# Latent attention's products paired, a feature map folded into its weights, and the order of a turn changed, in a six-layer kernel

### Which function is being tuned?

```python
# third layer: latent attention, 16 heads of 16, LAT = 64
kv_d, q_d = x @ kv_d_w, x @ q_d_w                    # x is rmsnorm(x, ln1_w)
k = concat([kv_d @ k_u_w, rope(x @ rope_k_w)])       # per head 8 plain, 8 rotated
q = concat([q_d @ q_u_w, rope(q_d @ rope_q_w)])
v = kv_d @ v_u_w
out = softmax(causal(q @ k.T / 4)) @ v @ o_w
# ... then h = x + out, and router logits rmsnorm(h, ln2_w) @ router_w + router_b

# fourth layer: 16 heads of 16
def feature_map(x):                                  # of q and of k, per head
    y = x * gamma + beta
    y = y - mean(y)
    return y * rsqrt(mean(y ** 2) + 1e-5)
attn = causal((feature_map(q) / 4 @ feature_map(k).T) ** 2)
o = (attn @ v) / (sum(attn) + 1e-5) @ Wo.T
```

### What does the change do?

- Third layer: products with the latents (`latT`) use the 64 rows of the half that they need, the lower half and the upper half of the rows by turns, in place of all 128 rows with zeros; the products of the keys with `xT` are a function of their own (`keys`), ahead of the maxima's transposes. Keys, plain and rotated, share one bank and the queries another.
- Third layer: the root-mean-square norm and the scaling go two turns ahead (`far`), and the transposes of `after` move ahead of `weighted`. The output's transposes go ahead of `scores_t`, behind the mask's four products (`causal_t`, cut out of `scores_t`). The logits of the first router, their product and their sum, are done a turn later (`older`).
- Layers one and two: the last step of the layer norm (`x_out`) goes behind `maxima`. The scaling of the queries (`q_stat`) goes from ScalarE to VectorE, behind `o_t`.
- Fourth layer: `gamma` and the subtraction of the mean are put into the weights of q and k once (`centred`, in six turns of the second layer, and the same for `beta`), and the feature map's first part is one addition. `qkv` is cut into `qk` and `v`, with `v` behind `outputs`. The transposes of the input go two turns ahead, and in a turn the whole map of `after` stands on VectorE ahead of the masking of `now`. On ScalarE `weigh(before, 1)` is first in a turn, `y` second and `map_square` third.

VectorE: the rotation, the feature map and its folding, and the order of a turn.

```diff
-                for s, tb, cc, dst in ((1, t1, C_SIN, rope2), (0, t0, C_COS, rope1)):
-                    wait(dve, ph, "qk_ps" if s == 0 else "rot_ps", i, 1)
-                    dve.tensor_tensor(dst[:, :, :], tb, CONST[:, cc:cc + P].unsqueeze(1).to_broadcast([P, 2 * KC, P]),
-                                      ALU.mult).then_inc(sems["rope_a" if s == 0 else "rope_b"], 1)
-
+                both = CONST[:, C_COS:C_COS + 2 * P].rearrange("p (w t) -> p w t", w=2).unsqueeze(2).to_broadcast([P, 2, KC, P])
+
+                def rotated(bank, dst, s_in, s_out_):
+                    wait(dve, ph, s_in, i, 1)
+                    dve.tensor_tensor(dst[:, :, :].rearrange("p (w c) t -> p w c t", w=2),
+                                      bank.rearrange("p (w c) t -> p w c t", w=2), both, ALU.mult).then_inc(sems[s_out_], 1)
+                rotated(t0, rope1, "k_ps", "rope_a")
+                rotated(t1, rope2, "q_ps", "rope_b")
                 wait(dve, ph, "rope_a", i, 1)
                 wait(dve, ph, "rope_b", i, 1)
...
                 if part == 0:
                     wait(dve, ph, "qk_ps", i, 1)
                     wait(dve, ph, "fm_q", i)
                     wait(dve, ph, "yt_ps", i)
-                    dve.tensor_tensor(fm1[:, :, :], src, g(0), ALU.mult).then_inc(sems["fm_g"], 1)
-                    wait(dve, ph, "fm_g", i, 1)
-                    dve.tensor_tensor(fm2[:, :, :], fm1[:, :, :], g(1), ALU.add).then_inc(sems["fm_b"], 1)
-                    wait(dve, ph, "fm_b", i, 1)
-                    dve.tensor_reduce(fms[:, 0, :], fm2[:, :, :], AX_X, ALU.add).then_inc(sems["fm_s"], 1)
-                    wait(dve, ph, "fm_s", i, 1)
-                    dve.scalar_tensor_tensor(fm1[:, :, :], in0=per_head(0), scalar=-1.0 / HD, in1=fm2[:, :, :],
-                                             op0=ALU.mult, op1=ALU.add).then_inc(sems["fm_c"], 1)
+                    dve.tensor_tensor(fm1[:, :, :], src, per_dim(1), ALU.add).then_inc(sems["fm_c"], 1)
...
+            def centred(step):
+
+                k = step // 3
+                w = W["w1_qk"][:, 512 * k:512 * k + 512].rearrange("p (h d) -> p h d", d=HD)
+                if step == 0:
+                    dve.wait_ge(s_row, 16 * len(ROWS))
+                    dve.wait_ge(s_w["e"], NW["e"])
+                    dve.tensor_reduce(rec[:, 0:1], R["gb"][:, HD:2 * HD], AX_X, ALU.add).then_inc(s_beta, 1)
+                    dve.wait_ge(s_beta, 1)
+                    dve.scalar_tensor_tensor(R["gb"][:, HD:2 * HD], in0=rec[:, 0:1].to_broadcast([P, HD]), scalar=-1.0 / HD,
+                                             in1=R["gb"][:, HD:2 * HD], op0=ALU.mult, op1=ALU.add).then_inc(s_beta, 1)
+                if step % 3 == 0:
+                    dve.tensor_tensor(fm1[:, :, :], w, per_dim(0), ALU.mult).then_inc(s_gain, 1)
+                if step % 3 == 1:
+                    dve.wait_ge(s_gain, k + 1)
+                    dve.tensor_reduce(fms[:, 0, :], fm1[:, :, :], AX_X, ALU.add).then_inc(s_sum, 1)
+                if step % 3 == 2:
+                    dve.wait_ge(s_sum, k + 1)
+                    dve.scalar_tensor_tensor(w, in0=per_head(0), scalar=-1.0 / HD, in1=fm1[:, :, :],
+                                             op0=ALU.mult, op1=ALU.add).then_inc(s_fold, 1)
...
-            def turn(now, before, after, old):
-                if old and "x_out" in old[0].fires:
-                    x_out(*old)
-                if ATTN1 in [t_[0] for t_ in (now, before, after) if t_]:
+            def turn(now, before, after, old, far, older):
+                if ATTN1 in [t_[0] for t_ in (now, before, after, far) if t_]:
                     if after:
                         feature_map(*after, 0)
+                    if old:
+                        x_out(*old)
+                    if after:
+                        feature_map(*after, 1)
                     if before:
                         divided(*before)
+                    if after:
+                        feature_map(*after, 2)
                     if now:
                         masked(*now, 0)
-                    if after:
-                        feature_map(*after, 1)
-                        feature_map(*after, 2)
-                    if now:
                         masked(*now, 1)
                     if before:
                         d2(*before)
                     return
-                if after:
-                    a0(*after)
                 if now:
                     maxima(*now)
+                if before and router(older):
+                    logits(*router(older))
+                if old and "x_out" in old[0].fires:
+                    x_out(*old)
+                if now:
                     maxima_t(*now)
                 if before:
                     divided(*before)
                 if after and after[0] is MLA0:
                     rope(*after)
+                if far and far[0] is MLA0:
+                    a0(*far)
                 if before and before[0] is not XATTN0:
                     o_t(*before)
+                if after and after[0] is ATTN0:
+                    q_stat(*after)
                 if router(old):
                     bits(*router(old))
                 if before:
                     d2(*before)
-                if router(old):
+                if router(old) and not now:
                     logits(*router(old))
                 if after and after[0] is XATTN0:
                     reference_features(*after)
+                if now and now[0] is XATTN0 and now[1] < 3 * KC:
+                    centred(now[1])
```

```diff
                 if ph is MLA0:
-                    kx, up = wv("wm_kx"), wv("wm_up", 3)
-                    free0(ph, i)
+                    up = wv("wm_up", 3)
+                    wait(pe, ph, "lat_sb", i, 1)
                     wait(pe, ph, "rope_b", i)
                     wait(pe, XATTN0, "x_ref", NB)
                     wait(pe, ROUTE0, "lg_sb", i - 3)
-                    columns(t1, KC, wv("wm_kr"), lambda k: xT[:, k, :])
-                    wait(pe, ph, "lat_sb", i, 1)
-                    for c_ in range(KC):
-                        ins = mm(t1[:, c_, :], W["wm_qr"][:, c_ * P:c_ * P + P], latT[:, :])
-                    ins.then_inc(sems["rot_ps"], 1)
                     for c_ in range(KC):
                         cs = slice(c_ * P, c_ * P + P)
+                        ins = mm(t0[:, c_, :], up[LO, 0, cs], latT[LO, :], start=False, stop=c_ == KC - 1, skip_group_check=True)
+                        mm(t1[:, KC + c_, :], W["wm_qr"][HI, cs], latT[HI, :])
+                    ins.then_inc(sems["k_ps"], 1)
+                    mm(M[:, 256:512], latT[LO, :], up[LO, 2, :]).then_inc(sems["v_ps"], 1)
+                    for c_ in range(KC):
+                        ins = mm(t1[:, c_, :], up[HI, 1, c_ * P:c_ * P + P], latT[HI, :])
+                    ins.then_inc(sems["q_ps"], 1)
+
+            def keys(ph, i):
+
+                if ph is not MLA0:
+                    return
+                free0(ph, i)
+                for part, w in enumerate((wv("wm_kx"), wv("wm_kr"))):
+                    for c_ in range(KC):
                         for k in range(KC):
-                            mm(t0[:, KC + c_, :], kx[:, k, cs], xT[:, k, :], start=(k == 0), stop=False)
-                        mm(t0[:, KC + c_, :], up[:, 0, cs], latT[:, :], start=False)
-                        ins = mm(t0[:, c_, :], up[:, 1, cs], latT[:, :])
-                    ins.then_inc(sems["qk_ps"], 1)
+                            mm(t0[:, KC * part + c_, :], w[:, k, c_ * P:c_ * P + P], xT[:, k, :],
+                               start=(part == c_ == k == 0), stop=False, skip_group_check=True)
...
-            def maps(now, before, after):
-
-                if after:
-                    a0(*after)
+            def maps(now, before, after, far):
+
                 if now:
                     y(*now)
                 if after:
-                    qkv(*after)
+                    qk(*after)
                 if before:
                     weighted(*before)
                 if now:
                     scores_of(*now)
                 if before:
                     outputs(*before)
+                if after:
+                    v(*after)
+                if before:
                     o_t(*before)
+                if far:
+                    a0(*far)
+                if before:
                     project(*before)
 
-            def turn(now, before, after, old):
-                if ATTN1 in [t_[0] for t_ in (now, before, after) if t_]:
-                    maps(now, before, after)
+            def turn(now, before, after, old, far, older):
+                if ATTN1 in [t_[0] for t_ in (now, before, after, far) if t_]:
+                    maps(now, before, after, far)
                     return
-                rt, late = router(old), after and after[0] is MLA0
+                rt = router(old)
                 if now:
```

(81 more changed lines are left out.)

26 lines of the change are left out of this document (8 added, 18 removed).

### Where does the old version spend its time?

One profiled execution on the slowest core, in us unless ns is written; L12 is line 12 of the kernel. 1 busy time (PEld: TensorE's weight loads), 2 busy tenths in 40 slices (PEclk: granted clock), 3 DMA queues, 4 the chain that ended last, 5 costly groups with the idle time before them and its releaser, 6 DMA issues.

```text
span 818.4 us, 15885 instructions
## 1 busy us (share of the span) xinstructions
PE 712.0 (87%) x5756; PEld 574.6 (70%) x5756; DVE 542.0 (66%) x1090; ACT 331.6 (41%) x627; POOL 46.7 (6%) x94
## 2 busy tenths in 40 slices
PE   6888899978898879995777776599999999999995
PEld 5666778866676648883444454388888888888884
DVE  2455556655656558768788648377777777777776
ACT  2444455653435334332454443133333333333341
POOL 0000111110112120000000001000000000000000
PEclk9999999999999999997899879799999999999998
DMA  8400000000000004311000000333434333343421
GB/s 294 158 2 2 2 2 2 2 2 1 2 2 1 2 2 135 120 41 38 1 1 1 1 1 0 81 95 110 115 92 132 90 116 108 97 127 90 124 81 52
DMA packets 19792, 47.57 MB, mean 58 GB/s; under 512 B 3029, under 2 KB 7253, under 8 KB 19742
## 3 DMA queue, kind: packets, MB, share of 16 engines
q1 hardware_dynamic: 19742, 46.89, 18.9%
HBM read 45.53 MB, written 1.35 MB: 57 GB/s over the span
## 4 chain that ended last, share of the span: by engine, by line
PE 69%; DVE 15%; ACT 6%; issue 6%; POOL 2%; DMA 1%; SPq 0%; DVEq 0%; ACTq 0%; POOLq 0%
PE T L1289 23%; PE S L1289 20%; PE OB L1289 11%; PE M L1289 10%; PE OB L1485 2%; DVE mxp L1009 2%; DVE SM L999 1%; PE S L1453 1%; ACT PT L632 1%; POOL rstd L454 1%; DVE X L1151 1%; ACT PT L636 1%; ACT mv L576 1%; PE M L1312 1%; PE T L1424 1%
## 5 line engine op out<-in xcount | busy, mean ns | idle before, releaser
L1289 PE MATMUL S<-blkl,hidh 128*128 128x256 f32 x328 | 93.8, 286 | 11.0 <-DVE hidl L1139 11.0
L710 ACT ACTIVATE hidh<-PT 128x512 fp32r<-128x512 f32 x82 | 51.9, 633 | 120.0 <-DVE PT L1134 120.0
L1289 PE MATMUL S<-blkh,hidh 128*128 128x256 f32 x328 | 93.3, 284 | 0.0
L1289 PE MATMUL S<-blkh,hidl 128*128 128x256 f32 x328 | 93.2, 284 | 0.0
L716 ACT ACTIVATE SM<-T 128x512 f32<-128x512 f32 x82 | 49.0, 598 | 100.0 <-PE T L1289 100.0
L1289 PEld LDWEIGHTS S<-blkl,hidh 128*128 128x128 f32 x328 | 62.9, 192 | 15.6 <-ACT hidh L710 12.1
L1009 DVE TENSOR_REDUCE mxp<-S 128x8 f32<-128x1024 f32 x48 | 56.5, 1220 | 23.6 <-PE S L1289 23.6
L1123 DVE SCALAR_TENSOR_TENSOR SM<-M,PR 128x512 f32<-128x512 f32 x40 | 27.7, 692 | 63.9 <-PE T L1289 51.6
L1289 PEld LDWEIGHTS S<-blkh,hidh 128*128 128x128 f32 x328 | 63.3, 193 | 3.4
L1289 PE MATMUL T<-HTl,blkh 128*128 128x512 f32 x164 | 65.6, 400 | 0.0
L1289 PE MATMUL T<-HTh,blkh 128*128 128x512 f32 x164 | 65.6, 400 | 0.0
(11 more groups left out here) (253 smaller groups left out, 1481.2 us busy)
## 6 DMA issues: line engine op xcount, KB each, us to landing
PR<-route_w SPq DMA_DIRECT2D x66, 256.0 KB, 3.8
blk<-in_blocks SPq DMA_DIRECT2D x41, 384.0 KB, 4.0
PR<-route_w SPq DMA_DIRECT2D x7, 512.0 KB, 3.8
CTXT<-in_ctxT SPq DMA_DIRECT2D x1, 1024.0 KB, 9.2
CTX<-in_ctx SPq DMA_DIRECT2D x1, 1024.0 KB, 11.0
out<-X SPq DMA_DIRECT2D x4, 256.0 KB, 2.2
X<-in_x SPq DMA_DIRECT2D x1, 768.0 KB, 7.5
w_qk<-in_w_qk SPq DMA_DIRECT2D x2, 256.0 KB, 4.0
```

The lines of the kernel that those rows point to most:

```text
L710: act.activation(hidh[half][:, :], hidm[half][:, :], ACT.Copy).then_inc(s_hh, 1)
L1289: return pe.matmul(out_, lhsT, rhs, start=start, stop=stop, **kw)
```

### What were the times without the change?

| what | us | TensorE busy | VectorE busy | ScalarE busy | granted clock |
|---|---|---|---|---|---|
| profiled execution, its own time | 820.19 | | | | |
| span | 818.4 | 712.0 | 542.0 | 331.6 | |
| first layer, 0 to 97 us | 97.00 | 78.04 | 46.06 | 41.21 | 1.00 |
| a stretch in it, 65.8 to 75.9 us | 10.10 | 8.79 | 5.96 | 4.58 | 1.00 |
| second layer, 97 to 172 us | 75.00 | 72.25 | 46.22 | 43.90 | 1.00 |
| first mixture, 300 to 374 us | 74.00 | 69.81 | 54.91 | 28.57 | 1.00 |
| memory read and routing, 480 to 530 us | 50.00 | 32.41 | 26.15 | 14.67 | 0.89 |
| second mixture, 530 to 818 us | 288.00 | 276.03 | 214.82 | 104.12 | 0.98 |

### What did the forecast say?

The prediction took TensorE to bound the third layer and a loop of VectorE and TensorE the fourth. It summed 823.3 - 15 - 11 - 1 = 796 us, with 780 to 808 us 8 times in 10.

### Did it help?

Faster: a run takes 4.2% less time than it did.

The kernel after takes 786.3 us (median of four runs, 785.1 to 788.0); the kernel before, run beside it, 821.9 us. The ratio is 0.958, with a 95% interval of 0.953 to 0.963.

The account below looks back on a forecast made before the run.

Parts of the forecast that it names:

- 15 us in the fourth layer: Fourth layer: eight turns, each with a loss of about 1.9 us, were forecast to give 15 us.
- 11 us in the third: Third layer: 1.4 us less in each of eight turns was forecast to give 11 us.
- 1 us in the first two: First and second layer: the norm's later last step and the folding were together forecast to take 1 us off.
- three of VectorE's passes of about 0.69 us each leave every turn: Fourth layer: removing three passes takes 2.1 us of VectorE's 9.4 us out of each turn.
- a loop of VectorE and TensorE: Fourth layer: said to bind it, with VectorE busy for 9.43 us of an 11 us stretch.
- The turn of about 9 us: Fourth layer: turn expected after the change, as products still wait for division, masking and the second half of the weights.
- The clock, of which nothing was counted: Fourth layer: granted clock of 0.84 may rise as TensorE idles less, or stay; no gain was counted.
- go away, since both are ready a turn earlier: Third layer: TensorE's waits for scaled input and its transpose, 0.51 and 0.72 us a turn, were to vanish.
- the 1.4 us forecast for a turn: Third layer: gain per turn from vanished waits, perhaps some tenths from paired half-row products, and the logits' move.
- fills a wait and saves little: First and second layer: the norm's last step, moved behind the maxima, was to fill a wait and save little.
- the folding's cost in the second layer: Second layer: folding adds some 5 us of VectorE's work, costing little because TensorE is busy nearly throughout.
- The half-row products: Third layer: products in pairs may save some tenths of a us more where they run beside each other.

### Why was the prediction right and wrong?

The forecast was 796 us, 27 us off, made up of 15 us in the fourth layer, 11 us in the third and 1 us in the first two. The kernel took 786.3 us, within the range that was given. The parts were not as forecast: by stretches of the two profiles the fourth layer gave 24.3 us, the third 0.2 us, the first with the start 9.6 us and the second 0.9 us. That the total came near is luck: the parts for the fourth and for the first two layers were too small, and the one for the third too large.

**The main cause: folding and new order in the fourth layer, neither without the other.** These are the turns, and in brackets the layer's stretch, of the kernels before and after and of two kernels between them:

| | three passes in the turn | folded into the weights |
|---|---|---|
| old order | 10.6 us at full clock (110.4) | 10.38 us (106.5) |
| new order | 10.21 us (104.5) | 8.13 us (86.1) |

The folding alone takes 3.9 us off the stretch, the order alone 5.9 us, both together 24.3 us. The stretches also hold first and last turns that ran at lower clocks; the turns at full clock give the same picture with 0.2, 0.4 and 2.5 us. In the old order the last steps of the feature map stood on VectorE behind the division and the first masking, these waited for TensorE's outputs, and TensorE's turn waited for the map. With the passes gone and the old order, 5.92 us of TensorE and then 4.37 us of VectorE followed each other in every turn of 10.38 us. The three passes filled a gap in which VectorE would have waited anyway: without them it waited 1.86 us for the outputs. The new order puts the whole map ahead of the masking, v behind the outputs and the input's transposes ahead by a turn. That opens the loop: TensorE no longer waits for the map. In that order the passes count in full (2.08 us a turn): ScalarE's square of the map stands ahead of its copy of the outputs, so with the three passes in place TensorE waited 2.00 us a turn behind them. With both changes TensorE is busy for 7.72 us of the 8.13; what sets these last 8.13 us was not tried. With the map's place on VectorE and the root's on ScalarE alone put back, a turn took 9.52 us, so 1.39 us of the 2.25 us between 10.38 and 8.13 are from that, and 0.86 us from the rest of the order, whose pieces were not tried one by one.

**The step that failed in the fourth layer** was "three of VectorE's passes of about 0.69 us each leave every turn, 2.1 us of VectorE's 9.4", taken as the start of the gain, with the order as a help. The forecast did name a loop of VectorE and TensorE, but it took the passes off VectorE's busy time and not off the loop; by itself their removal gave 0.2 us a turn. The turn of about 9 us was then sized too long by 0.9 us: products were expected to wait on for the division, the masking and the weights, and in the kernel after TensorE idles for 0.41 us a turn in all. The clock, of which nothing was counted, gave some more: seven turns took 77.0 us before, and at 10.6 us each they would have taken 74.2 us, so by this estimate about 2.8 us of the 24.3 are turns before that ran at a granted clock of 0.84 to 0.86. After, the turns from the first masking to the last ran at 1.00.

**The step that failed in the third layer** was that TensorE's waits for the scaled input and for its transpose, 0.51 and 0.72 us a turn, "go away, since both are ready a turn earlier". The transpose's wait did go. The scaled input still came too late for TensorE: the power that it needs stands on GpSimd behind the router's low part, whose input is ready only behind the exponentials. A wait of 0.68 us stayed, and with the two swapped on GpSimd turns fell from 13.72 to 12.91 us. The rest of the 1.4 us forecast for a turn went elsewhere. The turn is TensorE's stretch from the first scores to the transposed scores, plus the exponentials (4.00 us before, 3.69 after). Into that stretch the change moved work that had stood outside it, in the shadow of the exponentials: the product for v, the transposes of the output, the router's logits. TensorE's busy time in the stretch rose from 8.84 to 9.35 us while its idle time fell from 1.19 to 0.68 us, so the stretch is 10.03 us long in both kernels, and TensorE now stands idle for 1.17 us behind it. How much each of the moved pieces costs was not tried one by one. The 11 us were counted as if every wait and every piece of TensorE's work were on the loop.

The first two turns of the third layer even became longer, 14.0 us against 13.1. TensorE waits 3.82 and 2.74 us there for the exponentials, and then runs its score products at half of the full clock (a granted clock of 0.50 from 170.12 to 172.21 us):

```profile
169.02 1.16 PE L1314 MATMUL S<-negb,identb 128*128 128x512 bf16 x4 [3.82 <-ACT PT L631]
170.12 2.09 PE L1314 MATMUL S<-mv,stat 32*128 32x256 f32 x16
```

The same sixteen products take 1.15 us in later turns. The granted clock of these two turns is 0.88, and in the same turns of the kernel before it is 1.00, with waits of 2.65 and 1.68 us. All six kernels with one piece of the change put back or moved show the same two waits there, and these two turns at 0.83 to 0.89. The third turn takes 12.47 us instead of 14.34, and the four behind it 13.72 us instead of 14.03 to 14.07, 3.2 us less in all; the two longer turns take back 1.8 us of this, and what lies ahead of the first turn and behind the last is 1.3 us longer.

**The step that failed in the first layer** was that the norm's last step behind the maxima "fills a wait and saves little". There was a wait, but it was VectorE's own for GpSimd's root, and it stood ahead of the maxima on the loop: 0.67 us of wait, 0.41 us for the step. The maxima themselves waited for no scores in the first layer's turns from the third on, so there was no slack there. With this step alone put back ahead of the maxima, the turns go from 8.83 to 9.90 us, those of the kernel before, and the kernel goes from 786.3 to 793.4 us. The scaling of the queries, moved to VectorE, is worth 0.07 us a turn. The rest of the 9.6 us lies in the layer's first turns and the start; the first maxima stand at 16.2 us before, at 15.2 us after and at 13.5 to 15.7 us in the six kernels with one piece of the change put back or moved, so a part of it is how the start went in that execution.

**What held:** the folding's cost in the second layer is hidden; its passes take 4.2 us of VectorE there, and the stretch is 0.9 us shorter than before. The half-row products do run beside each other, as was expected:

```profile
217.26 0.37 PE L1314 MATMUL T<-latT,wm_up 64*128 64x128 f32 x1
...
217.26 0.37 PE L1314 MATMUL T<-latT,wm_qr 64*128 64x128 f32 x1
```

Both start at 217.26 us, one on each half of the rows. This is the mode of two tiles of 64 rows that the Trainium skill lists in TensorEngine Tiling (Array Packing), section Tiling Modes, and the trace agrees.

### What carries over to other kernels?

An engine that is busy for nine tenths of a turn is not thereby what sets the turn: follow the loop from one turn to the next across engines, and count only what lies on it. Passes that fill a wait save nothing until the order is changed so that the wait is gone, so price a removal and a reordering together, not one after the other. Where inputs are moved ahead by a turn, follow each of their producers on every engine's queue, small ones on GpSimd too, and look what the moved work now stands in front of.

### What was not expected of the hardware?

Two turns of the third layer ran partly at half of the full clock after waits of TensorE of 3.82 and 2.74 us, while waits of 2.65 and 1.68 us in the same turns of the kernel before left it at 1.00. With GpSimd's power ahead of the router's low part the first of these turns took even 14.84 us, at a clock of 0.83. In the fourth layer the opposite happened: turns of 8.13 us, with TensorE busy for 7.72 us, all ran at 1.00, where turns of 10.6 us and more, busy for 7.7 us at full clock, had fallen to 0.84 to 0.86 in every other turn. One of these falls, to a granted clock of 0.50 from 430 to 432 us, came with no single wait of TensorE over 1.24 us in the 10 us ahead of it. That TensorE's idle time in a turn is the reason is argued from these rows and not shown by a run of its own; with the old order and the folding, five turns of 10.38 us with 7.70 us busy stayed at 1.00.
